# A language-model tower with product-key experts: each group's dot products half a group later in VectorE's order

### What is the reference?

```python
s, idx = top_k(sub_scores, 8)                 # per head, two halves of the query
best_s, best_pos = top_k(all_scores, 8)       # 8 heads x 8 experts of 16384 per token
indices = take_along_axis(all_idx, best_pos)
w_down = w_down_embed[indices]                # 64 gathered rows per token
w_up = w_up_embed[indices]
x = gelu(einsum('nd,nhkd->nhk', q_tok, w_down))   # the dot products
vals = x * softmax(best_s)
out = einsum('nhk,nhkd->nd', vals, w_up)
```

### What was edited?

The dot products of group 1 move from the end of `tail` into `head`, those of group 0 take their place, those of group 2 move behind the picks of the attention, those of group 5 between the top-k of the halves, and those of groups 4, 6 and 7 are no longer cut in two. ScalarE's `bend`, `softmax` and `exponentials` and TensorE's `experts(5)` are moved to agree with it. No operation is added or removed.

```diff
 TensorE
                 experts(4, it)
-                experts(5, it)
...
                 if tower:
                     token_mix(it + 2)
+                if groups:
+                    experts(5, it)
+                if tower:
                     queries_keys(it + 2)
 ScalarE
+                scale_rows(4, it)
                 bend(5, it)
-                scale_rows(4, it)
+                if tower:
+                    softmax(it + 1)
                 scale_rows(5, it)
-                if tower:
-                    softmax(it + 1)
...
+                if tower:
+                    exponentials(it + 2, range(0, EARLY_HEADS))
                 if next_one:
                     bend(0, it + 1)
-                if tower:
-                    exponentials(it + 2, range(0, EARLY_HEADS))
 VectorE, head
-            first, second = range(0, GROUP // 2), range(GROUP // 2, GROUP)
+            LATE_ROWS = range(0, 6), range(6, 11), range(11, GROUP)
...
                     thresholds(it + 1, BITS_2)
+                dots(1, it)
+                if tower:
+                    thresholds(it + 1, BITS_3)
                 values(1, it)
-                if tower:
-                    thresholds(it + 1, BITS_3)
-                dots(2, it, first)
                 if tower:
                     chunks(it + 1)
...
                     if n < 4:
-                        dots(2, it, second[2 * n:2 * n + 2])
-                    elif n == 4:
+                        dots(2, it, range(4 * n, 4 * n + 4))
+                    elif n == 5:
                         values(2, it)
...
                     half_sums(it + 1)
-                dots(4, it)
-                if tower:
                     second_ffn(it + 1)
                     normalise(it + 1, h, xhat)
-                dots(5, it, range(0, 10))
+                dots(4, it)
                 if tower:
                     linear_attention(it + 1)
-                dots(5, it, range(10, GROUP))
-                if tower:
                     linear_attention_out(it + 1)
                 finish(0, it)
                 values(4, it)
...
                         top_halves(it + 1, pair)
-                    dots(6, it, first[2 * pair:2 * pair + 2])
-                    if pair == 0:
-                        values(5, it)
+                    if pair:
+                        dots(5, it, LATE_ROWS[pair - 1])
                 if tower:
                     choose(it + 1)
+                values(5, it)
+                if tower:
                     mark(0)
 VectorE, tail
                     embed(it + 2)
                 if groups:
-                    dots(6, it, second)
-                    dots(7, it, first)
+                    dots(6, it)
...
                     heads(it + 2)
                 if groups:
-                    dots(7, it, second)
+                    dots(7, it)
                 if next_one:
                     hand_over_numbers(1)
-                    dots(0, it + 1)
+                if tower:
+                    sides(it + 2)
                 if groups:
                     values(7, it)
-                if tower:
-                    sides(it + 2)
...
                     buckets(it + 2, range(TILES))
                 if next_one:
-                    dots(1, it + 1)
+                    dots(0, it + 1)
```

More of the change, by code:

```diff
@@ L778, in head @@
                     turned(it + 1, 4)
+                scale_rows(4, it)
                 bend(5, it)
-                scale_rows(4, it)
-                scale_rows(5, it)
                 if tower:
                     softmax(it + 1)
+                scale_rows(5, it)
             def tail(it, tower=True, groups=True, next_one=True):
@@ L1167, in head @@
                     thresholds(it + 1, BITS_2)
-                values(1, it)
+                dots(1, it)
                 if tower:
                     thresholds(it + 1, BITS_3)
-                dots(2, it, first)
+                values(1, it)
                 if tower:
@@ L1191, in head @@
                     half_sums(it + 1)
+                    second_ffn(it + 1)
+                    normalise(it + 1, h, xhat)
                 dots(4, it)
                 if tower:
-                    second_ffn(it + 1)
-                    normalise(it + 1, h, xhat)
-                dots(5, it, range(0, 10))
-                if tower:
                     linear_attention(it + 1)
-                dots(5, it, range(10, GROUP))
-                if tower:
                     linear_attention_out(it + 1)
```

### What did one profiled run look like?

The page is one execution under the profiler, slowest core; times in us unless marked ns, Lnnn a source line. Parts: engine busy times, 40 slices in busy tenths (PEclk is TensorE's granted clock), DMA queues, the critical chain, the costliest instruction groups (busy, mean ns, idle before and its releaser), DMA issues.

```text
span 10942.2 us, 119040 instructions
## 1 busy us (share of the span) xinstructions
PE 6671.8 (61%) x20046; PEld 3859.1 (35%) x20046; DVE 8329.3 (76%) x41188; ACT 3855.3 (35%) x10954; POOL 8067.1 (74%) x8329
## 2 busy tenths in 40 slices
PE   4566666665666666666666666666666666666663
PEld 3333333333333333333333333333333333333331
DVE  6777787787777777877877778778777777787784
ACT  1333333333333333333333333333333333333332
POOL 2777777777777777777777777777777777777777
PEclk7777777777777777777777777777777777777776
DMA  1333333333333333333333333333333333333333
GB/s 39 102 103 102 103 101 102 103 101 102 102 102 102 102 102 103 101 102 103 102 102 103 102 103 101 102 103 101 102 102 102 102 102 102 103 102 102 102 102 98
DMA packets 419437, 1098.56 MB, mean 100 GB/s; under 512 B 136161, under 2 KB 154210, under 8 KB 418914
## 3 DMA queue, kind: packets, MB, share of 16 engines
q0 software_dynamic: 397888, 1084.76, 34.7%
q1 hardware_dynamic: 21026, 9.45, 0.3%
HBM read 1085.28 MB, written 8.39 MB: 100 GB/s over the span
## 4 chain that ended last, share of the span: by engine, by line
POOL 46%; DVE 22%; issue 18%; PE 9%; DMA 2%; DVEq 2%; ACT 1%; POOLq 0%; SPq 0%; ACTq 0%; PEldq 0%
POOL ring L383 45%; DVE half_i L1069 5%; DVE half_s L1064 3%; PE ps_mix L596 3%; DVE ring L1140 2%; DMA ring<-table,x_index 2%; DVE best_p L1095 1%; DVE expert L1108 1%; POOL emb_rows L370 1%; PE ps_wide L477 1%; DVE masked_v L1104 1%; DVEq L833 1%; PE ps_wide L444 1%; DVE best_s L1089 1%; PE ps_pair L571 1%
## 5 line engine op out<-in xcount | busy, mean ns | idle before, releaser
L383 POOL DMA_INDIRECT ring<-table,x_index x8192 | 7939.0, 969 | 2722.0 <-issue 2462.5
L596 PE MATMUL ps_mix<-ring,cst 128*128 128x512 f32 x4096 | 2425.4, 751 | 801.4 <-ACT ring L751 801.4
L1140 DVE SCALAR_TENSOR_TENSOR ring<-ring,x_expert 128x128 f32<-128x128 f32 x8192 | 1838.2, 287 | 1149.0 <-DMA ring<-table,x_index 1144.3
L751 ACT ACTIVATE ring<-ring,value 128x128 f32<-128x128 f32 x8192 | 2452.7, 388 | 559.2 <-DVE value L1147 559.2
L596 PEld LDWEIGHTS ps_mix<-ring,cst 128*128 128x128 f32 x4096 | 983.9, 249 | 2039.2 <-issue 1151.6
L438 PE MATMUL ps_tr<-cst,xhat 128*128 128x128 f32 x512 | 155.3, 400 | 1430.8 <-DVE xhat L905 1430.8
L518 PE MATMUL ps_wide<-masked_v,weights 128*128 128x272 f32 x4096 | 1006.3, 400 | 27.6 <-DVE picked L1012 23.6
L518 PEld LDWEIGHTS ps_wide<-masked_v,weights 128*128 128x128 f32 x4096 | 760.8, 191 | 288.3 <-DVE picked L1012 117.9
L1140 DVE DVE_READ_ACCUMULATOR ring<-ring,x_expert 128x1 f32 x8192 | 668.2, 82 | 0.0
L438 PEld LDWEIGHTS ps_tr<-cst,xhat 128*128 128x128 f32 x512 | 70.7, 186 | 1560.8 <-DVE xhat L905 1537.2
L1016 DVE TENSOR_REDUCE hashed<-picked 128x136 f32<-128x544 f32 x512 | 548.1, 1071 | 46.7
(11 more groups left out here) (208 smaller groups left out, 10719.8 us busy)
## 6 DMA issues: line engine op xcount, KB each, us to landing
ring<-table,x_index POOLq DMA_INDIRECT x8192, 2.9
out<-out_rows SPq DMA_DIRECT2D x128, 64.0 KB
emb_rows<-emb,ids_now POOLq DMA_INDIRECT x128, 3.4
w_sb<-w POOLq DMA_DIRECT2D x2, 512.0 KB, 6.2
ring<-wq POOLq DMA_DIRECT2D x1, 512.0 KB, 8.3
ring<-keysT POOLq DMA_DIRECT2D x1, 512.0 KB, 9.0
ring<-wblk SPq DMA_DIRECT2D x1, 256.0 KB
cst<-consts SPq DMA_DIRECT2D x1, 174.5 KB
```

The costliest lines, as they stand in the source:

```text
L383: pool.indirect_dma_start(out=ring[:, g % RING, s, :, :].rearrange("p a d -> p (a d)"), out_offset=None, in_=table, in_offset=bass.Indirec ...
L596: mm = pe.matmul(ps_mix[:, :, :], ident, ring[:, g % RING, 4 * n:4 * n + 4, 1, :], start=(first and n == 0), stop=(g % (GROUPS // TILES) = ...
L751: ins = act.activation(ring[:, g % RING, s, 1, :], ring[:, g % RING, s, 1, :], ACT.Copy, scale=value[:, g % RING, s:s + 1])
L1140: ins = dve.scalar_tensor_tensor(row, row, 1.0, x_expert[:, t, :], ALU.mult, ALU.mult, accum_out=dot[:, g % 2, s:s + 1])
```

### How long did it take before?

| what | value |
|---|---|
| time, median of 3 runs | 10936.39 us (10930.92 to 10939.16) |
| profiled execution: its span (no other time of its own is given) | 10942.2 us |
| GpSimd (POOL) busy | 8067.1 us, 74% |
| VectorE (DVE) busy | 8329.3 us, 76% |
| TensorE (PE) busy | 6671.8 us, 61% |
| ScalarE (ACT) busy | 3855.3 us, 35% |
| gathers of expert rows (L383) | 8192, 7939.0 us, 969 ns each |
| idle time before them that is put down to issue | 2462.5 us |
| dot products (L1140) | 8192, 1838.2 us, 287 ns each |
| idle time of VectorE before them | 1149.0 us, of it 1144.3 us for a gather |

### What was predicted before the run?

GpSimd was taken to bound the kernel, waiting for VectorE's index. The gain of 129 us, less a small remainder of wait, gave 10,815 us, range 10,785 to 10,930 us; faster by over 0.2% had a chance of 0.77.

### Did it help?

Faster: a run takes 0.61% less time than it did.

| | before | after |
|---|---|---|
| time, median of 4 runs | 10936.83 us (10930.92 to 10939.16) | 10868.18 us (10857.67 to 10873.39) |
| span of the profiled execution | 10942.2 us | 10863.3 us |
| expert gathers: busy, mean of one | 7939.0 us, 969 ns | 7994.4 us, 976 ns |
| idle of GpSimd before them | 2722.0 us | 2591.6 us |
| VectorE's idle before the dot products | 1149.0 us | 377.9 us |

The ratio of the times is 0.9939, with a 95% interval of 0.9928 to 0.9951: about 69 us, or 1.1 us for each of 62 rounds.

What follows compares the result with a forecast made beforehand.

Steps and rivals of the forecast that it cites:

- The cause: GpSimd bounds the kernel and waits each round for the next sequence's first index, which VectorE, waiting for gathers, hands over late.
- The size of the wait: GpSimd's 62 index waits make 147.9 us, 2.39 a round; less the ordinary 0.3 us gap, about 129 us can be won.
- What comes back on VectorE: Waits for TensorE and ScalarE that dot products covered lie bare: about 11.5 us a round, below 15.6.
- 15.6 us of waits for gathers that nearly go: VectorE's waits of 2.83, 4.51 and 8.23 us in the round shown, the last for group 5's second half.
- the second feed-forward: From its input being turned to its result's use, up to 7 us less the half sums lie bare: about 6.
- the linear attention's query: Query comes 8.4 us after the result it is normalised from; beyond normalising and dot products, about 1 us bare.
- three small places: Bare waits at the rotations, the chunks and the linear attention's output, put at 1.5 us each.
- Slots: Ring slots, freed by TensorE, come free about 10 us later but still before their next gathers.
- The term that was mis-sized: The expected time of 10,815 us: the gain of 129 us less a small remainder of wait.

### Why was the prediction right, and which term was mis-sized?

**The cause.** The prediction said that GpSimd sets the time and loses 129 us of it waiting for the index of the next sequence, because VectorE comes late from waits for gathers. That is what the runs showed. Before, every round ran through one closed way: GpSimd gathers group 5, VectorE waits for it between two steps of the linear attention, goes on through the top-k, and hands over the index without which GpSimd can't begin the next sequence. GpSimd waited 148 us over 62 rounds for it. The change puts group 5's dot products behind the first top-k, so that VectorE no longer stands still for that gather (8.23 us in one round read from the trace). In a round after, the index comes 18 us early, and none of the 62 waits is left. In the profiled executions GpSimd's idle time before the gathers fell by 130 us; 55 us of that went again because the gathers themselves took longer, and the median time fell by 69 us. With groups 5 and 6 alone put back into the changed kernel it took 10930 us, the time of before (ratio 0.9998).

With these two groups alone moved in the kernel before, the wait was gone too, but the kernel took 10904 us, 36 us more than with the full change, because its gathers were held more often by a product of VectorE (below). With an operand of that product in PSUM, which takes this hold away, the two groups alone came to 10777 us and all of them to 10789 us. So groups 5 and 6 take the whole wait away, and the delays of groups 0, 1, 2, 4 and 7 bring no time but by shifting which gathers are held. Whether group 5 would do without group 6 was not tried.

**The size of the wait.** The prediction took 2.39 us a round less the ordinary gap of 0.3 us, 129 us in all. The idle time before the gathers fell by 130.4 us. This term was right.

**What comes back on VectorE.** Dot products that move no longer cover VectorE's waits for TensorE. About 11.5 us a round of such bare waits were forecast, against 15.6 us of waits for gathers that nearly go, and so some 4 us to spare. Measured, the waits for TensorE grew by 11.0 us a round and the waits for gathers fell by 12.5, to 3.7. That the sum came out is partly luck. The places that the prediction named had 7.9 us (the second feed-forward 4.3 and not 6, the linear attention's query 0.1 and not 1, three small places 3.5 and not 4.5); the picks of the attention, which it didn't name, had 4.1 us more, and other places 1.0 less. And with VectorE as busy as before (8329.3 and 8332.9 us) and GpSimd setting the round, what one kind of wait loses the others nearly have to gain. What the forecast needed is that VectorE keeps some room, and it did: the index is early, and the 3.7 us are that room.

**Slots.** The ring's slots were forecast to come free in time; GpSimd's waits for them were 0.3 us in all between 200 and 10600 us.

**The term that was mis-sized.** The prediction left 10,815 us: 129 us less a small remainder. The measured gain is 69 us, at 10868 us within the range, because the gathers' own duration was taken as fixed. It grew by 55.4 us (969 to 976 ns). VectorE marks the chosen candidates of each tile by a comparison (L1104 after) and a product (L1106 after). A gather that starts while the product multiplies two SBUF operands runs until after the product's end: at the mark of the first tile a gather took 2.25 us instead of 0.94, and one such gather came every round. Added up over the trace, the gathers that start in this product and end behind it exceed an undisturbed one by 75 us after and by 23 us before; 11 us more before are gathers that also met the comparison. That is 41 us of the growth; other meetings with VectorE's work grew by 25 us, and the rest of the gathers' time shrank by 11.

With one operand of that product in PSUM the changed kernel took 10789 us, the gather at this place 0.94 us and the product the same 1.49 us. The comparison (L1105 in that kernel), which has both operands in SBUF, was left as it was, and the gathers that meet it at the second tile's mark still took 1.50 us (a line each of VectorE's and GpSimd's timelines):

```profile
5152.16 0.82 DVE L1105 TENSOR_TENSOR masked_v<-best_bf,cand 128x1280 bf16<-128x1280 bf16 x1
5152.30 1.50 POOL L384 DMA_INDIRECT ring<-table,x_index  x1 [0.30 <-issue]
```

The Trainium skill, SBUF — State Buffer, section "Who interferes with whom", states that a VectorE instruction with two SBUF inputs contends with a GpSimd instruction that reads SBUF, and that this contention is an exclusive lock. By that rule the trace agrees: 2.25 us with both inputs in SBUF, 0.94 us with one. The same section says of an earlier probe that `tensor_tensor` did not stall a DMA; for these indirect gathers the measurement decides, and here it did stall them.

**Why the hold didn't count before.** The kernel before, with the same operand in PSUM, took 10933.49 us beside 10933.19 us. In it the holds at the first tile's mark fall behind group 5's gathers and ahead of the index, so they only shortened GpSimd's wait for it. One round before:

```profile
5058.13 1.27 POOL L383 DMA_INDIRECT ring<-table,x_index  x1 [0.30 <-issue]
5059.70 0.95 POOL L383 DMA_INDIRECT ring<-table,x_index  x1 [0.30 <-issue]
5062.21 0.94 POOL L383 DMA_INDIRECT ring<-table,x_index  x1 [1.56 <-DVE x_index L1113]
```

With the operand in PSUM the gathers of groups 6 and 7 took 23 us less over the trace and the wait grew by 15 us. The gathers of groups 0 to 5, which lie on the closed way and so should count in either kernel, came out 3 us longer; what a shorter one brings before was not tested. Once the wait is gone each held gather is paid in full. The same edit was worth about 80 us in the changed kernel (10868 to 10789 us), where it also found more to remove: the gathers shrank by 67.6 us there and by 21 us before.

### What carries over to other kernels?

When a wait of the bounding engine goes, that engine's own durations become the time, and delays that used to fall into the wait are paid from then on: look through its timeline for instructions longer than the median, and at what the other engines did as each began. In a closed way through several engines, find the one step whose landing starts it and move that; in this kernel moving the other steps of the same kind brought no time of its own. A cover that is taken away matters only against the room left in that engine's round. Sum the bare waits at every place where covering work goes away: here the second largest place, the picks of the attention, was left out, and the sum came out all the same.

### What did the runs show of the hardware?

Not every long instruction of VectorE holds a gather. In one round after, two gathers start while VectorE sums over one SBUF operand (L1110, 2.31 us from 5174.57 us), at 5175.62 and 5176.87 us, and take 0.94 us each; the product ahead of the sum, with two SBUF operands, costs a gather 1.3 us.

Where gathers and products meet is a matter of phase, and small reorderings shift it: with the wait gone alike, the gathers' busy time was 8017.9 us with groups 5 and 6 moved and 7994.4 us with all moved, with no gather added.

ScalarE loads its function tables more often after: the gelu of group 0 now stands between two runs of exponentials instead of ahead of both. By line (columns: how many, busy us and mean ns, idle us before), first before, then after:

```profile
L716 ACT ACT_TABLE_LOAD x64 | 82.1, 1283 | 1.1
...
L746 ACT ACT_TABLE_LOAD x64 | 82.1, 1283 | 1.1
```

```profile
L718 ACT ACT_TABLE_LOAD x127 | 162.9, 1283 | 12.5 <-issue 11.3
L748 ACT ACT_TABLE_LOAD x127 | 162.9, 1283 | 2.2
```

These are 126 loads of 1.283 us, 162 us of ScalarE's time, and they are nearly all of its growth of 181 us. With groups 5 and 6 alone moved there are none of them. With these two groups alone put back into the changed kernel all 126 are there, and the time is that of before (10930 us): they cost nothing that the time shows.
